# A full-height bias matmul in the expert blocks, and the first batch's query and key stacks loaded by another queue in halves

## The edit

There are two independent parts.

In the expert blocks the bias matmul now contracts over all 128 rows instead of 2. `unscale`, its weights, is 128 rows high with zeros below the first two, and `b2_ring`, its moving operand, spans all partitions of `ctxT`; VectorE clears `ctxT` once in the routing stage, and the loads of the two rows wait for that.

In the setup the stack loads of batch 0 go from ScalarE's queue to SyncE's. They are cut into two halves of the columns (16 loads in place of 8), with a semaphore for each half. The first scores wait for the first half alone; the scores of the fifth step and later wait for the second half too. The load of batches 4 to 7 (`load_x(2)`, 2 MB) is issued after the first half has landed, and the 29 initial writes of `rows_dram` after the second.

```diff
-        unscale = sb("unscale", [2, P], F16)
+        unscale = sb("unscale", [P, P], F16)
-        b2_ring = ctxT[0:2, :, :].rearrange("p a n -> p (a n)").bitcast(F16).rearrange("p (r n) -> p r n", r=AHEAD)
+        b2_ring = ctxT[:, :, :].rearrange("p a n -> p (a n)").bitcast(F16).rearrange("p (r n) -> p r n", r=AHEAD)
...
+        def stacks_of(i):
+
+            return ((qstack, (0, 0, 1, 1)), (kstack, (0, 1, 0, 1)))[i]
...
             # SyncE
+            sp.wait_ge(parts_stored, 64)
+            for c in range(2):
+                for i in (c, 1 - c):
+                    dst, order = stacks_of(i)
+                    for r, part in enumerate(order):
+                        sp.dma_start(dst[DH * r:DH * r + DH, 0, :, c * HALF:c * HALF + HALF],
+                                     qk_dram[2 * i + part].rearrange("(h d) n -> d h n", h=HEADS)[:, :, c * HALF:c * HALF + HALF]
+                                     ).then_inc(stacked if c else stacked_half, 16)
+
             sp.wait_ge(mask_made, T)
+            sp.wait_ge(stacked_half, 16 * STACKS)
             load_x(2)
             sp.wait_ge(consts_ready, CONSTS)
+            sp.wait_ge(stacked, 16 * STACKS * 2)
...
+            sp.wait_ge(b2_cleared, 1)
...
-                sp.dma_start(b2_ring[:, i % AHEAD, :],
+                sp.dma_start(b2_ring[0:2, i % AHEAD, :],
...
             # GpSimd
-            pool.memset(unscale[:], 1.0 / WSCALE).then_inc(consts_ready, 1)
+            pool.memset(unscale[:], 0.0).then_inc(consts_ready, 1)
...
+            pool.memset(unscale[0:2, :], 1.0 / WSCALE).then_inc(consts_ready, 1)
...
             # ScalarE
             for k in range(T):
-                if k == 3:
-
-                    for i in range(2):
-                        stack_parts(0, 0, i)
...
             # VectorE
             b2_parts()
+            dve.wait_ge(wo_done, 2 * NB)
+            dve.memset(ctxT[:, :, :], 0.0).then_inc(b2_cleared, 1)
             gate_choice(2)
...
             # TensorE
-                if s == 0 and u == 0:
+                if b == 0 and s == 0 and u == 0:
+                    pe.wait_ge(stacked_half, 16 * STACKS)
+                if (s == T // 2 if b == 0 else s == 0) and u == 0:
                     pe.wait_ge(stacked, 16 * STACKS * (b + 1))
```

More of the change, by code:

```diff
@@ L254, in gnn_moe @@
         stacked = sem("stacked")
+        stacked_half = sem("stacked_half")
         v_proj_done = sem("v_proj_done")
@@ L300, in gnn_moe @@
         b2_stored = sem("b2_stored")
+        b2_cleared = sem("b2_cleared")
         w1_copied = sem("w1_copied")
@@ L337, in due @@
             return range(first + (by[s - 1] if s else STEPS - late), first + by[s])
-        CONSTS = 5 + 2 + GROUP + TAIL
+        CONSTS = 5 + 2 + GROUP + TAIL + 1
         MORE_CONSTS = E + (E - 2) + 6
@@ L661, in stack_parts @@
             def stack_parts(bb, par, i):
-                both = isinstance(bb, int) and bb == 0
-                act.wait_ge(parts_stored, 64 * bb + (64 if both else 32 * i + 32))
-                dst, order = ((qstack, (0, 0, 1, 1)), (kstack, (0, 1, 0, 1)))[i]
+                act.wait_ge(parts_stored, 64 * bb + 32 * i + 32)
+                dst, order = stacks_of(i)
                 for r, part in enumerate(order):
```

## The program it belongs to

```python
h = x + gnn(layernorm(x), adj)           # 4 heads; scores clipped to +-10, -10 where adj is 0
xf = layernorm(h).reshape(-1, 128)       # 8192 tokens
probs = softmax(xf @ gate_w + gate_b)    # 8 experts
cw = top-2 of probs, zero elsewhere
for e in range(8):
    hid = gelu(xf @ W1[e] + b1[e])       # 128 -> 256
    y = hid @ W2[e] + b2[e]              # 256 -> 128
    acc += cw[:, e] * y
out = h + acc
```

## Where the time went without the edit

| what | value |
|---|---|
| median of 3 runs | 874.87 us |
| profiled execution, its own time | 875.36 us |
| its span | 873.6 us |
| PE busy | 731.4 us (84%) |
| DVE busy | 735.1 us (84%) |
| ACT busy / POOL busy | 579.6 us / 555.8 us |
| stretch 0 to 44 us: PE busy, granted clock, DMA share | 18.10 us, 0.78, 0.90 |
| stretch 720 to 850 us (expert blocks): PE busy, granted clock | 129.90 us, 1.00 |
| the same stretch: DVE busy, ACT busy, POOL busy | 106.23, 88.77, 61.35 us |
| stack loads (`stack_mem<-qk_dram`), 64 of them: median from issue to landing | 4.8 us |

### One profiled run, no edit

One profiled execution on the slowest core, in us unless ns is written; L12 is line 12 of the kernel. 1 busy time (PEld: TensorE's weight loads), 2 busy tenths in 40 slices (PEclk: granted clock), 3 DMA queues, 4 the chain that ended last, 5 costly groups with the idle time before them and its releaser, 6 DMA issues.

```text
span 873.6 us, 20979 instructions
## 1 busy us (share of the span) xinstructions
PE 731.4 (84%) x6443; PEld 375.9 (43%) x6443; DVE 735.1 (84%) x2121; ACT 579.6 (66%) x1136; POOL 555.8 (64%) x569
## 2 busy tenths in 40 slices
PE   4379699999999999999999885846313999999995
PEld 2312223323323233233232223735202888888884
DVE  4668999999999999999999999876621888878883
ACT  4367577897897978979977675535002666666662
POOL 1210547797887987978879998677771444444443
PEclk9579989999999999999999997555555999999998
DMA  8962201403204014041050003001111222222210
GB/s 284 266 93 72 74 1 36 111 2 102 46 25 122 2 43 104 2 108 38 26 121 2 1 2 97 17 22 45 53 54 42 53 56 68 67 67 63 56 48 1
DMA packets 46448, 54.40 MB, mean 62 GB/s; under 512 B 7540, under 2 KB 29137, under 8 KB 46338
## 3 DMA queue, kind: packets, MB, share of 16 engines
q10 hardware_dynamic: 13824, 25.17, 11.1%
q1 hardware_dynamic: 27554, 19.31, 8.8%
q0 software_dynamic: 4960, 8.58, 3.1%
HBM read 34.03 MB, written 20.75 MB: 63 GB/s over the span
## 4 chain that ended last, share of the span: by engine, by line
PE 43%; DVE 30%; POOL 10%; issue 9%; DMA 3%; ACT 2%; SPq 1%; POOLq 0%; ACTq 0%; DVEq 0%
DVE rspread L957 7%; PE score_ps L1438 7%; PE sum_ps L1452 6%; PE side_ps L1468 6%; DVE w L936 6%; DVE prob_ring L936 5%; POOL rows_dram L550 5%; PE sum_ps L1676 4%; PE score_ps L1398 2%; PE score_ps L1399 2%; PE score_ps L1400 2%; PE sum_ps L1678 2%; PE sum_ps L1682 2%; PE sum_ps L1680 2%; DVE prob_ring L946 2%
## 5 line engine op out<-in xcount | busy, mean ns | idle before, releaser
L1438 PE MATMUL score_ps<-stack_mem 128*128 128x512 f16 x512 | 158.1, 392 | 28.5 <-DVE prob_ring L936 13.5
L709 ACT ACTIVATE prob_ring<-prob_ring 128x1024 f32<-128x1024 f32 x128 | 134.1, 1053 | 49.7 <-DVE prob_ring L936 38.5
L936 DVE SCALAR_TENSOR_TENSOR w<-score_ps,limit 128x1024 f32<-128x1024 f32 x128 | 152.7, 1211 | 17.0 <-PE score_ps L1438 16.8
L490 POOL TENSOR_TENSOR ctx_sb<-ctx_sb,rspread 128x512 f32<-128x512 f32 x108 | 139.3, 1290 | 41.7 <-DVE rspread L957 33.4
L557 POOL DMA_INDIRECT out_x<-xn,limit x91 | 89.5, 983 | 115.8 <-DVE xn L1300 109.9
L709 ACT ACTIVATE w<-w 128x1024 f32<-128x1024 f32 x128 | 134.1, 1054 | 43.0 <-DVE w L936 42.3
L936 DVE SCALAR_TENSOR_TENSOR prob_ring<-score_ps,limit 128x1024 f32<-128x1024 f32 x128 | 153.1, 1202 | 0.9 <-PE score_ps L1438 0.7
L495 POOL TENSOR_TENSOR ctx_acc<-ctx_acc,ctx_sb 128x512 f32<-128x512 f32 x93 | 119.2, 1281 | 7.3
L831 ACT ACTIVATE xn<-score_ps,vec 128x128 f32<-128x128 f32 x364 | 103.9, 368 | 14.9 <-PE score_ps L1400 14.8
L1438 PEld LDWEIGHTS score_ps<-stack_mem 128*128 128x128 f16 x512 | 29.4, 98 | 192.9 <-issue 78.4
L957 DVE STREAM_SHUFFLE rspread<-prob_ring 128x256 f32<-128x256 f32 x256 | 101.4, 448 | 0.0
(11 more groups left out here) (227 smaller groups left out, 1488.6 us busy)
## 6 DMA issues: line engine op xcount, KB each, us to landing
stack_mem<-qk_dram ACTq DMA_DIRECT2D x64, 256.0 KB, 4.8
ctx_sb<-rows_dram SPq DMA_DIRECT2D x91, 66.5 KB, 1.9
qk_dram<-qk_hi ACTq DMA_DIRECT2D x16, 256.0 KB, 3.0
qk_dram<-qk_lo ACTq DMA_DIRECT2D x16, 256.0 KB, 3.8
x<-in_adj SPq DMA_DIRECT2D x4, 512.0 KB, 7.5
ctx_sb<-in_adj SPq DMA_DIRECT2D x4, 512.0 KB, 10.0
w<-in_L_ffn_W SPq DMA_DIRECT2D x4, 512.0 KB
rows_dram<-gather SPq DMA_DIRECT2D x29, 66.5 KB, 8.9
```

The lines of the kernel that those rows point to most:

```text
L490: pool.tensor_tensor(fresh, fresh, by, ALU.mult).then_inc(scaled_ready, 1)
L709: act.activation(prob_at(s, u), prob_at(s, u), ACT.Exp, scale=1.0 / SCORE).then_inc(exp_done, 1)
L936: dve.scalar_tensor_tensor(out=prob_at(s, u), in0=score_ps[:, 2 * u:2 * u + 2, :], scalar=-LIMIT * SCORE, in1=limit[:, k:k + 1, half * HAL ...
L1438: ins = pe.matmul(score_ps[:, h, :], kstack[:, par, h, k * P:k * P + P], qstack[:, par, h, half * HALF:half * HALF + HALF], start=True, st ...
```

## Forecast, written ahead of the run

The prediction took TensorE to bound the expert blocks, busy 129.90 of 130 us, about 2.08 us a block. Its terms summed as 875 - 22 (bias matmul) - 10 (setup) + 1 (clear) = 844 us, range 832 to 861.

## On the chip

Run time went down by 3.6%.

The changed kernel takes 844.66 us (843.04 to 845.97, four runs), against 876.64 us for the kernel before in the same comparison; the ratio is 0.9642, with a 95% interval of 0.9604 to 0.9681. One of the four runs of the kernel before took 2024.2 us and is left out of the ratio, which is taken over the fast runs. The changed kernel is faster by 3.6%. The span of the profiled execution falls from 873.6 to 842.0 us, by 31.6 us.

The account below looks back on a forecast made before the run.

Parts of the forecast that it names:

- the main cause: Expert blocks: a full-height bias matmul flows like its neighbours, 0.39 us instead of 0.68, giving back up to 0.29 us a block.
- Its rival: Expert blocks: the pause belongs to the f16-to-f32 change or waits and stays; with late half loads 880 us; no separate chance.
- The step that missed: Expert blocks: VectorE, close behind TensorE, limits the gain to 0.24 us a block, 22 us over 91 blocks.
- The setup's term: Setup, batch 0: earlier stack loads cut TensorE's idle 10.82 us; counted as 10 us off the end.
- The clear: Routing stage: one clear of 128x1024 on VectorE adds about 1 us, on a path mostly waiting for GpSimd's scatters.

## Afterwards

### Why the prediction was right, and which terms were off

The prediction was 844 us, within 832 to 861, with a chance of 0.86 for a gain of over 2%; measured were 844.66 us and a gain of 3.6% (ratio 0.9642, interval 0.9604 to 0.9681). The total hides three terms that were each off, and their errors cancelled: that the time came out within 1 us is luck, while the direction and the main cause were as forecast.

**The main cause: the bias matmul's two rows broke TensorE's stream.** The prediction read pauses in the trace of before, one ahead of the two-row matmul and more behind it, 0.68 us from the last hidden matmul to the third one after it, and forecast 0.39 us for an operand as tall as its neighbours. Measured after the change: 0.39 us. Its rival, that the pauses belong to the waits or to the change from f16 to f32, fell: with the operands alone cut back to two rows, the waits, types and order kept, that stretch is 0.69 us, the block 2.08 us, and the kernel 863.27 us, 18.6 us slower than the changed one. Of the 31.6 us that the span lost, 18.76 lie in the expert blocks.

**What a tall operand is.** With the bias matmul over 64 rows the pauses were those of two rows (0.69 us, 866.38 us), over 100 rows there were none (0.39 us, 843.35 us); each was run once. In the timelines the weight load of the two-row operand starts 0.14 us after the start of the matmul before it, and the full-height load behind it 0.20 us after the short matmul's start. With 128 or 100 rows each of the two loads starts together with the matmul before it and is hidden behind that. The two-row and the 64-row matmul lose 0.10 us ahead of the bias matmul (0.15 in place of 0.05) and 0.20 us behind it.

The Trainium skill, "TensorEngine Tiling (Array Packing)", section "Key Properties", says that a change of the tiling mode drains TensorE. If a matmul over 2 or 64 rows runs in another mode than its full-height neighbours, which no run here shows by itself, it would pay a drain on the way in and one on the way out by that rule, and the trace agrees with that: 0.10 us more ahead of the bias matmul and 0.20 us behind it. The same page of the Trainium skill, section "Available Configurations", lists tiles of 32, 64 and 128 rows; that 100 rows flowed like 128 agrees with it, if 100 rows take a tile of 128.

**The step that missed: who takes the rest of the block's gain.** The prediction counted 0.24 us a block, 22 us in all, instead of the full 0.29 us, because VectorE was close behind. Measured were 18.8 us, 0.21 us a block. The engine named was only a part of it. Most blocks do run at TensorE's 1.78 us; every fourth takes 1.91 us, which goes with VectorE reading its table of experts for four blocks. That is 0.13 us in one block of four, under 3 us in all, and no run changed this read. The larger part belongs to SyncE's queue, which the prediction did not look at: for each block it read two addresses from a table in about 0.7 us and issued two loads, about 1.85 us in all, more than TensorE's 1.78. The blocks loaded ahead ran out, and four times two blocks ended 2.45 to 2.94 us apart. With one table read for four blocks these four were gone, the time from the end of the first block to that of the last fell from 167.44 to 163.75 us, and SyncE's waits for finished blocks rose from 0.7 to 45.1 us. That kernel took 838.93 us, 5.7 us less than the changed one. About 3 us of this were gained while the first blocks were being loaded, where the table reads had held up the start.

**The setup's term was too small.** Forecast were 10 us; the first scores started 12.93 us earlier (35.47 us instead of 48.40), and all of it reached the end: the expert blocks were entered 12.84 us earlier, and with the setup of before put back beside the tall matmul the kernel took 860.61 us, 16.0 us more than the changed one; in its traced run the mask started 3.3 us later, for a cause that is not shown. The prediction took nearly all of TensorE's wait of 10.82 us for the stack loads, and that wait did shrink by 10.10 us, to 0.72. What it named but gave no price is the rest: ScalarE's eight issues stood between its copies of the adjacency mask (it issued for 2.75 us before the fourth copy began), and without them the mask was turned 2.83 us earlier, by 34.75 us instead of 37.58. About half of the whole gain came from the transfers that went out ahead of the stack loads: with the loads issued by ScalarE as before, but the 2 MB load of x and the row writes held back until they had landed, the first scores started at 41.56 us, 6.8 us earlier than before, and the kernel took 851.57 us. The other 6.1 us come with the move of the loads to SyncE's queue in halves: 2.24 us in the mask and 3.85 us in TensorE's wait. How much of the 3.85 us is the queue's and how much the halves' was not separated.

**The clear cost nothing.** Forecast was 1 us; it takes 0.91 us on VectorE, which waits 1.41 us for ScalarE right behind it, and the work from the first scores to the expert blocks took 619.88 us after 619.79. The sum as forecast was -22, -10 and +1, so -31 us; measured -18.8, -12.9 and 0, so -31.7 us.

### What to carry to other kernels

In a stream of full-height matmuls a matmul over a few rows can cost more in pauses than in columns: compare, in the timeline, the start of its weight load with that of its neighbours', and try it at full height with zeros, if the operand is at hand. When the engine that bounds a loop gets faster, count every queue's work per turn, that of the DMA issues with their table reads too: here SyncE's queue, with 1.85 us of work in a block of 2.08, became a bound when TensorE's share fell to 1.78. Before a stage whose first input comes from DRAM, see which transfers without hurry are issued ahead of that input, and hold them back.

### What the runs showed that was not expected

The prediction compared 2 rows with 128 alone. The pause does not grow with the missing rows: 2 and 64 rows cost the same 0.69 us from the last hidden matmul to the third one after it, and 100 rows the same 0.39 us as 128.

Reading two registers from a table on SyncE takes 0.7 us (the median of 91 reads in the changed kernel; 0.89 at most), more than issuing either of the two loads for which they are read (0.35 and 0.27 us). One read for four blocks gave the kernel 5.7 us.
